# Gathers released in pairs by a chunk's sum, and both similarity matmuls in one slot from two halves of the rows

## What was changed

A lot of four gathers becomes a pair. A pair no longer waits for an earlier landing: pair q waits until the sum of chunk `pace_chunk(q)` of the window is done, and pairs follow each other three slots apart. The normalised rows `xn` are written twice, side by side, so that their transpose has 128 rows, with the same values in rows 0 to 63 and 64 to 127. The second half of the projected keys `pk_m` lies in rows 64 to 127. The two similarity matmuls stand one behind the other in slot 34, the first on rows 0 to 63 into bank `XA`, the second on rows 64 to 127 into bank `GO`; before, the second stood in slot 36 and waited until ScalarE had copied the first out of `XA`. The two transposes of `rwkv` and `xn` are 128 columns wide instead of 64, and the one-column matmul (`fence`) ahead of each is gone.

```diff
+def pace_chunk(q):
+    return 3 * (22 + 3 * q) // 4 - LAG
...
-        pk_m = sb("pk_m", [C, 2 * HEADS * KEYS], F32)
+        pk_m = sb("pk_m", [P, HEADS * KEYS], F32)
-        rwkv = sb("rwkv", [P, C], F32)
+        rwkv = sb("rwkv", [P, P], F32)
-        xn = sb("xn", [P, C], F32)
-        xnT = sb("xnT", [C, T], F32)
+        xn = sb("xn", [P, 2, C], F32)
+        xnT = sb("xnT", [P, T], F32)
...
-                for q in range(GROUPS):
-                    h, first = q // (GROUPS // PICKED), q % (GROUPS // PICKED) * LUMP
-                    if q > 1:
-                        before = (q - 2) * LUMP
-                        pool.wait_ge(S[f"pick{before // TILES}_in{before % TILES // LUMP}"], 16 * LUMP * (t + 1))
+                for q in range(PACES):
+                    h, first = q * PACE // TILES, q * PACE % TILES
...
+                    if Bb:
+                        wait(pool, S["pv_done"], PER * (t - 4) + pace_chunk(q))
...
-                    for n in range(first, first + LUMP):
+                    for n in range(first, first + PACE):
...
                 if s == 17:
                     pe.wait_ge(S["rwkv_ok"], b + 1)
-                    fence(XA[:, 320:321])
-                    tr(XA[0:C, 320:448], rwkv[:, :], id_f[:, :]).then_inc(S["rw_tr"], 1)
+                    tr(XA[:, 320:448], rwkv[:, :], id_f[:, :]).then_inc(S["rw_tr"], 1)
...
                 if s == 32:
                     pe.wait_ge(S["xn_ok"], b + 1)
-                    fence(XA[:, 0:1])
-                    tr(XA[0:C, 0:P], xn[:, :], id_f[:, :]).then_inc(S["xn_tr"], 1)
+                    tr(XA[:, 0:P], xn[:, :, :].rearrange("p a c -> p (a c)"), id_f[:, :]).then_inc(S["xn_tr"], 1)
                 if s == 34:
                     pe.wait_ge(S["xnT_ok"], b + 1)
-                    mm(XA[:, :], xnT[:, :], pk_m[:, 0:512], start=True, stop=True).then_inc(S["sim_mm"], 1)
-                if s == 36:
-                    pe.wait_ge(S["sim_ok"], 2 * b + 1)
-                    mm(XA[:, :], xnT[:, :], pk_m[:, 512:1024], start=True, stop=True).then_inc(S["sim_mm"], 1)
+                    wait(pe, S["gkv_ok"], b - 1)
+                    wait(pe, S["gweight_ok"], b)
+                    for side, bank in enumerate((XA, GO)):
+                        lo = side * C
+                        mm(bank[:, :], xnT[lo:lo + C, :], pk_m[lo:lo + C, :], start=True, stop=True).then_inc(
+                            S["sim_mm"], 1)
...
-                for side, at in ((0, 35), (1, 37)):
-                    if s == at:
+                for side, bank in enumerate((XA, GO)):
+                    if s == 35 + side:
...
-                        a(sim[:, side], XA[:, :].rearrange("p (h k) -> p h k", h=HEADS), ACT.Copy).then_inc(S["sim_ok"], 1)
+                        a(sim[:, side], bank[:, :].rearrange("p (h k) -> p h k", h=HEADS), ACT.Copy).then_inc(S["sim_ok"], 1)
```

More of the change, by code:

```diff
@@ L59 @@
 LUMP = 4
-GROUPS = GATHERS // LUMP
+PACE = 2
+PACES = GATHERS // PACE
 RELAY = PICKED * T
@@ L173, in tower @@
         fence_t = sb("fence_t", [P, 4], F32)
-        order_p = sb("order_p", [P, GROUPS + 1], F32)
+        order_p = sb("order_p", [P, PACES + 1], F32)
         wd1 = scratch_s[:, 14720:14720 + C]
@@ L335, in _ @@
             sp.dma_start(tw_d[0:1, :], time_w[None, TIME_LEN - T:]).then_inc(S["tw_w"], 16)
-            sp.wait_ge(S["consts"], 17)
+            sp.wait_ge(S["consts"], 18)
             sp.dma_start(tw_d[1:2, :], junk[0:1, 0:T]).then_inc(S["tw_w"], 16)
@@ L448, in window @@
                     sp.wait_ge(S["xnT_ok"], b + 1)
-                    sp.dma_start(xn_d[bass.ds(b, 1)].rearrange("a c t -> (a c) t"), xnT[:, :]).then_inc(S["xn_w"], 16)
+                    sp.dma_start(xn_d[bass.ds(b, 1)].rearrange("a c t -> (a c) t"), xnT[0:C, :]).then_inc(S["xn_w"], 16)
                 if Tl:
@@ L506, in _ @@
             g.memset(xxT[:, :], 0.0).then_inc(cs, 1)
+            g.memset(rwkv[:, :], 0.0).then_inc(cs, 1)
             for n, m in enumerate((eT2[C:C + 1, :, :], meanT[C:C + 1])):
-                pool.wait_ge(cs, 11 + n)
+                pool.wait_ge(cs, 12 + n)
                 g.memset(m, 1.0).then_inc(cs, 1)
-            pool.wait_ge(cs, 13)
+            pool.wait_ge(cs, 14)
             g.iota(key_code[:, :, :], [[CODE, KEYS], [0, TOPK]], base=0, channel_multiplier=0,
@@ L519, in _ @@
                    allow_small_or_imprecise_dtypes=True).then_inc(cs, 1)
-            pool.wait_ge(cs, 17)
+            pool.wait_ge(cs, 18)
             for m, base, step, op, fill in ((id_f[:, :], 0, -1, ALU.not_equal, 1.0),
@@ L530, in _ @@
                             fill=MASKED, base=0, channel_multiplier=1).then_inc(cs, 1)
-            n = 22
+            n = 23
             for m, s0, s1 in ((sel_s, (0, CI, 2 * CI), (SIDE0_ROWS, SIDE0_ROWS + CJ, SIDE0_ROWS + 2 * CJ)),
@@ L578, in window @@
                 pool.wait_ge(S["gidx_ok"], t + 1)
-                for q in range(GROUPS):
-                    h, first = q // (GROUPS // PICKED), q % (GROUPS // PICKED) * LUMP
-                    if q > 1:
-                        before = (q - 2) * LUMP
-                        pool.wait_ge(S[f"pick{before // TILES}_in{before % TILES // LUMP}"], 16 * LUMP * (t + 1))
-                    wait(pool, S["order_ok"], GROUPS * (t - 1) + q + 1)
+                for q in range(PACES):
+                    h, first = q * PACE // TILES, q * PACE % TILES
+                    wait(pool, S["order_ok"], PACES * (t - 1) + q + 1)
                     if first == 0:
                         wait(pool, S["gmm"], PICKED * (t - 1) + h + 1)
-                    g.tensor_tensor(order_p[:, q:q + 1], order_p[:, GROUPS:], order_p[:, GROUPS:], ALU.add).then_inc(
+                    if Bb:
+                        wait(pool, S["pv_done"], PER * (t - 4) + pace_chunk(q))
+                    g.tensor_tensor(order_p[:, q:q + 1], order_p[:, PACES:], order_p[:, PACES:], ALU.add).then_inc(
                         S["order_ok"], 1)
-                    for n in range(first, first + LUMP):
+                    for n in range(first, first + PACE):
                         at = h * TILES + n
@@ L603, in fence @@
                 mm(column, id_b[:, :], id_b[:, 0:1], start=True, stop=True)
-            pe.wait_ge(S["consts"], 38)
+            pe.wait_ge(S["consts"], 39)
             pe.wait_ge(S["loads_w"], 48)
@@ L616, in _ @@
                 k, r = n // 4, (n % 4) * D_KEY
-                last = mm(PD[n // HEADS][0:C, (n % HEADS) * KEYS:(n % HEADS + 1) * KEYS],
+                lo = n // HEADS * C
+                last = mm(PD[n // HEADS][lo:lo + C, (n % HEADS) * KEYS:(n % HEADS + 1) * KEYS],
                           pkqT[r:r + D_KEY, k, :], keysT[r:r + D_KEY, k, :], start=True, stop=True)
@@ L731, in chunk_sum, with gathered @@
                     S["pv_done"], 1)
-            def gathered(s, t, b, par):
+            def gathered(s, t, b, par, F=False):
                 for n in range(GATHERS):
@@ L741, in gathered @@
                         wait(pe, S["gkv_ok"], b)
+                        if F:
+                            pe.wait_ge(S["sim_ok"], 2 * b + 4)
                     if at % LUMP == 0:
@@ L796, in tail @@
                         if F:
-                            pe.wait_ge(S["sim_ok"], 2 * t + 4)
+                            pe.wait_ge(S["sim_ok"], 2 * t + 3)
                     else:
@@ L863, in window @@
                         tail(s, t, F)
-                        gathered(s, t, t, par)
+                        gathered(s, t, t, par, F)
                     if Cc:
@@ L883, in _ @@
                 act.wait_ge(S["pk_step"], HEADS * (n + 1))
-                a(pk_m[:, n * 512:(n + 1) * 512], PD[n][0:C, :], ACT.Copy).then_inc(S["pk_ok"], 1)
+                a(pk_m[n * C:(n + 1) * C, :], PD[n][n * C:(n + 1) * C, :], ACT.Copy).then_inc(S["pk_ok"], 1)
             act.wait_ge(S["toep_tr"], 1)
@@ L972, in front @@
                     wait(act, S["xn_w"], 16 * b)
-                    a(xnT[:, :], XA[0:C, 0:P], ACT.Copy).then_inc(S["xnT_ok"], 1)
-                for side, at in ((0, 35), (1, 37)):
-                    if s == at:
+                    a(xnT[:, :], XA[:, 0:P], ACT.Copy).then_inc(S["xnT_ok"], 1)
+                for side, bank in enumerate((XA, GO)):
+                    if s == 35 + side:
                         act.wait_ge(S["sim_mm"], 2 * b + side + 1)
                         wait(act, S["shifted_ok"], 2 * b)
-                        a(sim[:, side], XA[:, :].rearrange("p (h k) -> p h k", h=HEADS), ACT.Copy).then_inc(S["sim_ok"], 1)
+                        a(sim[:, side], bank[:, :].rearrange("p (h k) -> p h k", h=HEADS), ACT.Copy).then_inc(S["sim_ok"], 1)
                 if s == 61:
@@ L1118, in _ @@
             v.tensor_copy(sp_u[:, :, :, :], sp_f[:, :, :, :]).then_inc(S["span_ok"], 1)
-            dve.wait_ge(S["consts"], 38)
+            dve.wait_ge(S["consts"], 39)
             grid = id_f[:, :].rearrange("p (n a) -> p n a", n=TILES)
@@ L1255, in front @@
```

(4 more changed lines are left out.)

## What the kernel has to compute

```python
# x: (128, 128, 64) after a layernorm; 8 heads, 64 keys a side, 16 best
q = (x @ Wq_pk).reshape(b, n, 2, 8, 32).transpose(2, 0, 1, 3, 4)
sim = einsum('pbnhd,pkhd->pbnhk', q, pk_keys)          # two sides of 8 x 64
scores, idx = top_k(sim, 16)                           # per side
score = scores[0][..., :, None] + scores[1][..., None, :]
index = idx[0][..., :, None] + 64 * idx[1][..., None, :]
final_scores, pk_idx = top_k(score.reshape(b, n, 8, 256), 16)
w, ind = softmax(final_scores), take_along_axis(index, pk_idx) + offset_of_head
k = einsum('bnhk,bnhkd->bnhd', w, keys_table[ind])
v = einsum('bnhk,bnhkd->bnhd', w, values_table[ind])
out = causal_attention((x @ Wq) * 64 ** -0.5, k, v) @ Wo
```

## Where the time went without the edit

| what | value |
|---|---|
| median of three runs | 11929.14 us |
| the profiled execution: own time, span | 11941.61 us, 11939.8 us |
| granted TensorE clock | 0.992 of full speed |
| TensorE matmuls (PE), share of the span | 93% |
| TensorE weight loads (PEld) | 52% |
| VectorE (DVE) | 88% |
| ScalarE (ACT) | 49% |
| GpSimd (POOL) | 41% |
| from 3000 to 9000 us: PE busy, DVE busy | 5764.73 us, 5598.61 us |
| indirect DMA on GpSimd (L591), 4096 times | 1035 ns each |
| chain that ended last | PE 44%, DVE 26%, issue 11%, SP queue 7%, DMA 6% |

### Its profile

One profiled execution on the slowest core, in us unless ns is written; L12 is line 12 of the kernel. 1 busy time (PEld: TensorE's weight loads), 2 busy tenths in 40 slices (PEclk: granted clock), 3 DMA queues, 4 the chain that ended last, 5 costly groups with the idle time before them and its releaser, 6 DMA issues.

```text
span 11939.8 us, 218898 instructions
## 1 busy us (share of the span) xinstructions
PE 11090.4 (93%) x48235; PEld 6150.2 (52%) x48235; DVE 10564.2 (88%) x45616; ACT 5876.5 (49%) x13725; POOL 4869.5 (41%) x5410
## 2 busy tenths in 40 slices
PE   6379999999999999999999999999999999999997
PEld 5244555555555555555555555555555555555554
DVE  2599999999999999999999999999999999999963
ACT  1134555555555555555555555555555555555553
POOL 6454343434434344343434434344443434434320
PEclk9999999999999999999999999999999999999997
DMA  5145454454444545444454544544454454544441
GB/s 124 30 115 129 112 124 115 117 128 116 120 116 121 124 113 125 118 118 122 117 128 113 125 114 120 124 117 125 115 126 114 118 127 116 124 112 123 121 115 42
DMA packets 1401199, 1379.41 MB, mean 116 GB/s; under 512 B 680979, under 2 KB 1256952, under 8 KB 1351160
## 3 DMA queue, kind: packets, MB, share of 16 engines
q1 hardware_dynamic: 1259512, 1089.41, 37.0%
q0 software_dynamic: 141056, 284.50, 9.4%
HBM read 1188.68 MB, written 202.13 MB: 116 GB/s over the span
## 4 chain that ended last, share of the span: by engine, by line
PE 44%; DVE 26%; issue 11%; SPq 7%; DMA 6%; ACT 3%; POOL 2%; DVEq 1%; ACTq 0%; POOLq 0%
PE ps_o L730 20%; PE ps L719 7%; DVE W L1174 6%; PE ps L713 5%; DMA kv_c<-kv_d 4%; SPq L388 3%; DVE hot_s L1444 3%; PE ps_g L744 2%; DMA rows_d<-rowsT_s 2%; PE ps_c L822 2%; PE ps_c L829 2%; SPq L394 2%; SPq L359 1%; DVE pair_hot L1396 1%; PE ps_c L810 1%
## 5 line engine op out<-in xcount | busy, mean ns | idle before, releaser
L1174 DVE SCALAR_TENSOR_TENSOR W<-ps,E 128x512 f32<-128x512 f32 x6144 | 4197.9, 683 | 854.4 <-PE ps L719 853.0
L591 POOL DMA_INDIRECT scratch_s<-pick_d,gidx x4096 | 4239.9, 1035 | 1160.2 <-issue 1043.4
L930 ACT ACTIVATE E<-ps 128x512 f32<-128x512 f32 x6144 | 3543.9, 592 | 1923.8 <-PE ps L713 1907.3
L730 PE MATMUL ps_o<-W,table_s 128*128 128x512 f32 x8192 | 4173.9, 594 | 0.0
L719 PE MATMUL ps<-scratch_s,sel_d 128*128 128x512 bf16 x6144 | 2351.5, 383 | 302.2 <-ACT E L930 154.5
L587 POOL TENSOR_TENSOR order_p<-order_p 128x1 f32<-128x1 f32 x1024 | 373.4, 365 | 5281.5 <-DVE gidx L1477 5224.1
L713 PE MATMUL ps<-scratch_s,sel_s 128*128 128x512 bf16 x6144 | 2331.1, 379 | 0.0
L730 PE MATMUL ps_o<-W,scratch_s 128*128 128x512 f32 x4096 | 2079.8, 592 | 0.0
L744 PEld LDWEIGHTS ps_g<-gweight,scratch_s 128*128 128x128 f32 x8192 | 1391.4, 195 | 1303.6 <-issue 1228.4
L730 PEld LDWEIGHTS ps_o<-W,table_s 128*128 128x128 f32 x8192 | 1559.3, 190 | 637.9 <-issue 56.9
L719 PEld LDWEIGHTS ps<-scratch_s,sel_d 128*128 128x128 bf16 x6144 | 759.6, 124 | 1601.3 <-ACT E L930 832.6
(11 more groups left out here) (247 smaller groups left out, 13168.8 us busy)
## 6 DMA issues: line engine op xcount, KB each, us to landing
scratch_s<-rows_d SPq DMA_DIRECT2D x3072, 128.0 KB, 5.0
table_s<-tab_d SPq DMA_DIRECT2D x256, 1024.0 KB
scratch_s<-tab_d SPq DMA_DIRECT2D x128, 1024.0 KB, 5.3
rows_d<-rowsT_s SPq DMA_DIRECT2D x128, 768.0 KB
scratch_s<-pick_d,gidx POOLq DMA_INDIRECT x4096
kv_c<-kv_d SPq DMA_DIRECT2D x128, 512.0 KB, 8.2
kv_d<-kv_out SPq DMA_DIRECT2D x192, 256.0 KB
kv_d<-kv_g SPq DMA_DIRECT2D x128, 128.0 KB, 1.9
```

The lines of the kernel that those rows point to most:

```text
L591: g.indirect_dma_start(picks[:, h, n, :], None, pick_d[h], bass.IndirectOffsetOnAxis(gidx[:, par, at:at + 1], 0)).then_inc(S[f"pick{h}_in{ ...
L730: mm(PO[:, :], table_of(j), W[:, j % WD, :], start=c == 0, stop=c == CHUNKS - 1).then_inc(S["pv_done"], 1)
L930: a(E[:, j % ED, :], PS[j % PSN][:, :], ACT.Exp).then_inc(S["exp_ready"], 1)
L1174: v.scalar_tensor_tensor(W[:, j % WD, :], PD[j % PDN][:, :], float(TOPK), E[:, j % ED, :], op0=ALU.is_lt, op1=ALU.mult).then_inc(S["weight ...
```

## Expected

TensorE was taken to set the pace: 1.1 - 0.4 + 0.2 = 0.9 us a window, about 110 us over some 125 windows, a quarter lost to waits, leaving 85 us: 11845 us, 8 in 10 between 11760 and 11925.

## Timing with the edit

Change in run time: +0.70%.

The changed kernel takes 12017.82 us (median of eight runs, 11998.04 to 12037.92) against 11935.97 us for the kernel before (eight runs, 11919.73 to 11947.88): ratio 1.0070, 95% interval 1.0059 to 1.0081. It is slower, by about 82 us.

What follows compares the result with a forecast made beforehand.

Steps and rivals of the forecast that it cites:

- Gathers: I count zero: Gather issue on GpSimd: no matmul on gathered tiles waits today, so pacing them takes no wait away; counted as zero.
- TensorE sets the pace, so 0.9 us less of its work a window shortens the window: Whole window, about 87 us of TensorE work: 0.9 us less work each, about 110 us over some 125 windows.
- The matmul term: Similarity matmuls on TensorE: the second hides beside the first, saving up to 1.1 us; L822 gives back about 0.4 us.
- The two fences: One-column matmuls ahead of the two transposes: removing them saves an estimated 0.1 us each, 0.2 us a window.
- An average of 93%: VectorE's busy share from 3000 to 9000 us; with ScalarE's back-to-back copies, a quarter of the gain was let go to waits.
- the other side of the trade: L822 matmuls on the upper half of the rows come out of hiding and give back about 0.4 us a window.
- The strongest way to the other side: Last gather pairs land behind other transfers; TensorE stands 1.5 us a window before the last lot, giving about 12000 us.

## Review

### Why the prediction was wrong

The prediction was 11845 us, a gain of 85 us; the change lost 82 us (12017.82 against 11935.97 us). Two steps failed. The main cause of the loss is the late gathers: with the lots of four put back into the changed kernel, and nothing else, it took 11929.44 us, ratio 0.9998 to the kernel before. They cost their time at one load, `kv_c`, the keys and values of the attention stage, for which TensorE waits in slot 1 of every second window: with this load issued some 6 us earlier the kernel with the late pairs took 11880.38 us, 5 us from the same kernel with lots.

**"Gathers: I count zero" was the step that turned the sign.** It was argued that no matmul waits for a gathered tile, so moving the gathers neither takes nor adds a wait. True of those matmuls; what was not asked is what else is being moved when the gathers move. Issued in lots that wait for landings, the 32 gathers of a window were issued within 43 to 45 us. In the windows whose `kv_c` is waited for (at the start of the next window), the last was issued 76 us after the start of the window, and `kv_c` at 83 us. Paced by chunk sums they go on until 91 us. One such case before the change, first GpSimd, then the DMA queue of SyncE (start us, us):

```profile
6066.98 0.94 POOL L591 DMA_INDIRECT scratch_s<-pick_d,gidx  x1 [0.30 <-issue]
6068.23 0.94 POOL L591 DMA_INDIRECT scratch_s<-pick_d,gidx  x1 [0.30 <-issue]
```

```profile
6076.19 0.40 SPq L472 DMA_DIRECT2D kv_c<-kv_d  x1
```

One such case in the changed kernel, again first GpSimd:

```profile
7506.97 0.99 POOL L597 DMA_INDIRECT scratch_s<-pick_d,gidx  x1
7508.26 0.94 POOL L597 DMA_INDIRECT scratch_s<-pick_d,gidx  x1 [0.30 <-issue]
...
7513.44 0.97 POOL L597 DMA_INDIRECT scratch_s<-pick_d,gidx  x1
7514.71 0.94 POOL L597 DMA_INDIRECT scratch_s<-pick_d,gidx  x1 [0.30 <-issue]
```

```profile
7508.74 0.51 SPq L476 DMA_DIRECT2D xnT_c<-xn_d  x1
7509.61 0.40 SPq L478 DMA_DIRECT2D kv_c<-kv_d  x1
```

Between the issue and the landing of `kv_c` the gathers move 328 KB where they moved 12 KB, and the load takes 8.47 us where it took 7.99 us (means of the loads of these windows from 1500 to 11000 us, 54 after the change and 55 before); it is issued at 82.9 us of the window in both kernels. The Trainium skill, page "DMA: Bandwidth & Descriptors", section "Issuing engines are not separate DMA queues", says that transfers issued by different engines run on the same DMA engines and interleave; the trace agrees in so far as gathers and load are moved in the same 8 us.

That the bytes beside the load are what lengthens it is argued, not shown. With the pairs two slots apart in the changed kernel 21 KB were moved beside it and it took 7.76 us, which fits; with the pairs alone put into the kernel before, 304 KB were moved beside it and it took 8.02 us, hardly more than the 7.99 us without them, which does not.

TensorE had no slack there: it already waited for that load, 64.0 us in the middle 9500 us, a row of the profile that the prediction does not use. After the change it waits 84.8 us, on average 1.57 us instead of 1.19 us in every second window. The page of the profile before had named the same load in the chain that ended last, at 4% of the span.

The wait costs more than its length. After some of the waits the granted TensorE clock is 0.50, the lower level of 1.2 GHz, and the matmuls behind the wait take longer. The timeline of PE in the changed kernel:

```profile
7516.04 0.28 PE L753 MATMUL ps_g<-gweight,scratch_s 128*128 128x8 f32 x2
7520.09 1.16 PE L819 MATMUL ps_c<-xnT_c,wq_t 64*128 64x128 f32 x8 [3.76 <-DMA kv_c<-kv_d]
7521.17 0.58 PE L726 MATMUL ps<-scratch_s,sel_d 128*128 128x512 bf16 x1
7521.54 0.64 PE L720 MATMUL ps<-scratch_s,sel_s 128*128 128x512 bf16 x1
...
7526.01 0.38 PE L726 MATMUL ps<-scratch_s,sel_d 128*128 128x512 bf16 x1
```

The busy times of the same kernel in three stretches ahead of, behind and well behind that wait (busy us of PE, PEld, DVE, ACT and POOL, then the granted clock, the DMA share and GB/s) give the clock:

```profile
7510.00:7515.00 5.00, 5.00 (x33) 3.62 (x32) 2.97 (x18) 1.38 (x3) 1.48 (x3) 1.00 1.14 213
7521.50:7524.50 3.00, 3.00 (x6) 1.32 (x5) 2.71 (x16) 1.57 (x3) 0.00 (x0) 0.50 1.05 270
7526.00:7530.00 4.00, 4.00 (x20) 2.36 (x18) 3.79 (x20) 1.85 (x5) 0.00 (x0) 1.00 0.33 65
```

From 1500 to 11000 us the clock was at 0.50 for 41.0 us before the change and 88.7 us after it. At half speed that is at most (88.7 - 41.0) / 2 = 24 us more. The windows tell what it came to: beyond the length of a quiet window (one that does not begin with this wait) and beyond the wait itself, a window with the wait takes 88.13 - 86.64 - 1.19 = 0.30 us before and 88.91 - 86.77 - 1.57 = 0.57 us after, which is about 15 us more over 54 such windows, beside the 21 us of longer waits (84.8 - 64.0). With the 0.13 us by which each of the 108 windows grew, 14 us, these make up the 49 us that the 54 pairs of windows lost in that time. With `kv_c` issued some 6 us earlier no wait for it and no stretch at the lower clock was left in these 9500 us.

**"TensorE sets the pace, so 0.9 us less of its work a window shortens the window" was the step that lost the gain.** The matmul term was sized well: the two similarities overlap wholly, and from the test of chunk 26 to that of chunk 28 TensorE needs 0.81 us less (3.60 + 1.30 against 3.26 + 2.45 us). The Trainium skill, page "TensorEngine Tiling (Array Packing)", section "Theoretical Speedup", gives up to twice the speed where the contracted size is at most 64, and the trace agrees: both are done within 1.14 us (6161.61 to 6162.75), where each took 1.12 us. The two fences, counted at 0.2 us, were worth nothing beside the transposes widened with them: the intervals that held them changed by 0.00 and +0.03 us.

But in this stretch TensorE's work does not set the pace; VectorE, as far as the rows show, does. Busy times from the mask of chunk 18 to that of chunk 46 in a quiet window, first before, then after (busy us of PE, PEld, DVE, ACT and POOL, then clock, DMA share and GB/s):

```profile
6028.43:6075.52 47.09, 46.73 (x203) 24.34 (x202) 47.02 (x224) 27.28 (x64) 32.87 (x37) 1.00 0.52 141
```

```profile
6062.26:6109.55 47.29, 46.32 (x203) 24.71 (x202) 47.15 (x224) 27.27 (x64) 29.95 (x39) 1.00 0.49 134
```

VectorE is busy 47.02 of 47.09 us, and 47.15 of 47.29 us after the change. An average of 93% had been read as a margin; it is a full stretch and some pauses elsewhere. TensorE is nearly as busy, 46.73 us, and the busy time alone does not tell the two apart; what became of the relief does. TensorE's lead lasts four chunks (0.83 us at the test of chunk 28, 0.80 us at that of chunk 31), is gone at that of chunk 34, and ends in waits for the exponentials (131.3 us before, 210.9 us after, from 1500 to 11000 us): TensorE's transposes in slot 40 need what VectorE makes in slots 36 and 37, and ScalarE copies their results between two exponentials. What did reach VectorE was the other side of the trade: the matmuls that came out of hiding put the test of chunk 27 0.34 us later, VectorE's mask of that chunk started 0.16 us later, and the quiet window grew from 86.64 to 86.77 us. With those matmuls moved behind chunk 27, and lots of four, the quiet window was 86.65 us: the delay is gone, and the 0.8 us still do not shorten it. That kernel took 11904.28 us all the same, 24 us less than the kernel before, in the windows with the wait for `kv_c`; so the similarities and the moved matmuls together were worth something, but at that load and not where the prediction had it. No run gave VectorE less to do, so that it sets the pace rests on its busy time and on what the relief of TensorE did not do.

**The strongest way to the other side** was said to be the last gathers landing late, with TensorE standing 1.5 us a window before them, at 12000 us. That the time came near is luck, for the wait is another: ahead of the gathered matmuls PE stands 1.2 us in the middle 6000 us (their weight loads, which run ahead, 22.3 us). With `kv_c` issued earlier such waits remain (1.3 us in the middle 9500 us), and no window is longer for them.

Left open is what in the late gathers delays the load, and why the pairs cost 48 us on the kernel before (11976.88 against 11928.33 us) but 88 us beside the new similarities (12017.82 against 11929.44 us). The load landed 0.7 us later in the window in the second case. In the trace with the pairs alone the wait for `kv_c` is 61.7 us, no longer than before; the time at the lower clock is 75.1 us instead of 41.0 us, beside fewer and longer waits. The first chunk also starts later with pairs than with lots, at 702 to 705 us against 696 to 701 us, and no run tells why.

### What to carry to other kernels

Before spreading transfers over a longer time, look for what else is loaded in that time and whether somebody already waits for it: a load with a wait in the list of waits has no slack, and whatever lands it later is paid in full. The better cure was to issue that load earlier: with it the changed kernel with lots took 54 us less and the one with pairs 137 us less. Read an engine's share by stretch, not over the whole: TensorE at 96% and VectorE at 93% on average was TensorE at 99% and VectorE at 100% in just the stretch where TensorE was relieved. Where two engines are that full, relieving one of them is the test of which sets the pace.

### What the runs showed of the hardware that was not expected

A short wait of TensorE can cost more than its length, through the clock: here a quarter as much again before the change (0.30 beside 1.19 us) and a third after it (0.57 beside 1.57 us). The granted clock in the records is 1.00 or 0.50 and nothing between, and behind a wait of 3.76 us the test matmuls took 0.58 to 0.63 us instead of 0.38 us. From 1500 to 11000 us each stretch at the lower level lay beside a wait for `kv_c`: before the change 11 of 51 such waits had one (they were 1.37 to 3.30 us long), after it 26 of 46 (1.48 to 3.76 us). The length of the wait alone does not decide: waits of 2.05 us before and 2.19 us after had none, and neither had one of 2.95 us in the changed kernel that ended at 11035 us. The Trainium skill, page "TensorE: Matmul & The Clock Gate", Part 1, describes the two levels; the records agree. With the waits gone, the spread of the runs fell too, from 28 us (8 runs before the change) to 2.4 us (5 runs, pairs with the load moved forward).

Two float32 matmuls on opposite halves of the rows, writing to different banks, run pass by pass side by side at no visible cost to each other: 0.69 and 0.59 us a pass, as alone.
